# The first load halved, a bias handled later, and products that nobody reads

**Profiler page.** The page is one execution under the profiler, slowest core; times in us unless marked ns, Lnnn a source line. Parts: engine busy times, 40 slices in busy tenths (PEclk is TensorE's granted clock), DMA queues, the critical chain, the costliest instruction groups (busy, mean ns, idle before and its releaser), DMA issues.

```text
span 434.0 us, 5612 instructions
## 1 busy us (share of the span) xinstructions
PE 366.4 (84%) x1639; PEld 241.8 (56%) x1639; DVE 235.1 (54%) x885; ACT 147.7 (34%) x350; POOL 165.4 (38%) x250
## 2 busy tenths in 40 slices
PE   5999999899997980114899999999999999999930
PEld 4788886567775650003438566474756657464620
DVE  2555553787888888878663736513130311059450
ACT  1433332444685885330031120403112030347600
POOL 0310043001567884001703542436344243564853
PEclk9999999999999995555699999999999999999985
DMA  8945544500132554900301452515433272689641
GB/s 270 302 137 171 168 145 147 178 0 2 49 123 100 194 170 148 11 0 2 87 12 52 88 116 63 76 51 109 120 84 48 53 138 69 113 280 373 219 163 48
DMA packets 49630, 50.75 MB, mean 117 GB/s; under 512 B 12137, under 2 KB 42562, under 8 KB 49602
## 3 DMA queue, kind: packets, MB, share of 16 engines
q1 hardware_dynamic: 43650, 40.32, 31.6%
q0 software_dynamic: 5952, 10.10, 11.6%
HBM read 32.97 MB, written 17.43 MB: 116 GB/s over the span
## 4 chain that ended last, share of the span: by engine, by line
PE 62%; DVE 12%; POOL 11%; issue 6%; DMA 4%; ACT 1%; POOLq 0%; SPq 0%; DVEq 0%; ACTq 0%
PE ps L816 16%; PE ps L785 15%; PE ps L615 7%; PE ps L623 6%; PE ps L599 6%; PE ps L757 3%; PE ps L693 3%; POOL rstd L1412 3%; DVE qexp L1031 2%; PE ps L706 2%; PE ps L772 1%; DMA out<-h_all 1%; DMA heads<-ysum,idx 1%; POOL ysum L1465 1%; POOL xg L1458 1%
## 5 line engine op out<-in xcount | busy, mean ns | idle before, releaser
L816 PE MATMUL ps<-wdn_s,ht_all 128*128 128x256 f32 (+1 forms) x384 | 95.4, 394 | 0.0
L785 PE MATMUL ps<-xgt,wup_s 128*128 128x512 f32 (+1 forms) x192 | 88.0, 610 | 0.1
L816 PEld LDWEIGHTS ps<-wdn_s,ht_all 128*128 128x128 f32 (+1 forms) x384 | 67.7, 189 | 25.0 <-issue 18.4
L1360 ACT ACTIVATE ht_all<-ps,bup_s 128x512 f32<-128x512 f32 (+1 forms) x48 | 33.0, 687 | 122.6 <-PE ps L785 122.6
L1458 POOL DMA_INDIRECT xg<-table,idx x32 | 32.4, 1013 | 89.8 <-DVE idx L1158 46.4
L785 PEld LDWEIGHTS ps<-xgt,wup_s 128*128 128x128 f32 (+1 forms) x192 | 33.3, 182 | 48.0 <-issue 48.0
L1465 POOL DMA_INDIRECT ysum<-yb,idx x24 | 40.6, 1693 | 46.5 <-DVE yb L1190 41.0
L1190 DVE TENSOR_SCALAR yb<-ps,gate 128x256 f32<-128x256 f32 x24 | 11.6, 484 | 55.7 <-PE ps L816 55.7
L599 PE MATMUL ps<-wqkv_s,heads 128*128 128x264 f32 x128 | 33.8, 413 | 5.9 <-DMA heads<-xt 5.2
L706 PE MATMUL ps<-wp_s,turned 128*128 128x264 f32 x128 | 33.7, 385 | 0.0
L599 PEld LDWEIGHTS ps<-wqkv_s,heads 128*128 128x128 f32 x128 | 26.1, 205 | 11.0 <-issue 6.2
(11 more groups left out here) (191 smaller groups left out, 526.4 us busy)
## 6 DMA issues: line engine op xcount, KB each, us to landing
wdn_s<-wdn SPq DMA_DIRECT2D x8, 640.0 KB
heads<-xt SPq DMA_DIRECT2D x8, 512.0 KB, 3.8
h_all<-x SPq DMA_DIRECT2D x8, 512.0 KB, 5.1
ht_all<-xtq SPq DMA_DIRECT2D x8, 512.0 KB, 3.6
table<-x SPq DMA_DIRECT2D x32, 128.0 KB, 1.7
ysum<-x SPq DMA_DIRECT2D x32, 128.0 KB, 1.8
h_all<-ysum SPq DMA_DIRECT2D x8, 512.0 KB, 8.7
out<-h_all SPq DMA_DIRECT2D x8, 512.0 KB, 5.2
```

The source lines that it names most:

```text
L785: mm = pe.matmul(ps[0:width, f % 2, :], wup_s[:, c, f * P:f * P + width], xgt[:, c, :], start=(c == 0), stop=(c == C - 1))
L816: mm = pe.matmul(ps[:, bank, 0:D], mid[0:rows_, f, j * P:(j + 1) * P], wdn_s[0:rows_, f, :], start=(f == 0), stop=(f == FT - 1))
L1360: act.activation(mid[0:width, f, :], ps[0:width, f % 2, :], ACT.Silu, bias=bup_s[0:width, e // GS, f:f + 1]).then_inc(s_mid, 1)
```

**Starting point.**

- three runs (us): 437.48, 437.6, 438.69; median 437.6
- profiled execution (us): 435.77, span of the core 434.0
- TensorE busy: 366.4 us, 84% of the span
- VectorE / ScalarE / GpSimd busy: 54% / 34% / 38%
- mean granted TensorE clock: 0.925 of full speed
- chain of waits, largest parts: TensorE 62%, VectorE 12%, GpSimd 11%

**Task.**

```python
qkv = jnp.einsum('bnd,ed->bne', H, W_qkv) + b_qkv
q, k, v = (qkv[0], qkv[1], qkv[2])         # after a reshape to 16 heads
k = _phi(k)                                # elu(k) + 1
kv = jnp.einsum('bhnd,bhnv->bhdv', k, v)
k1 = k.sum(axis=2)
...
out = jnp.einsum('bnd,ed->bne', out, W_proj) + b_proj
mu = out.mean(axis=-1, keepdims=True)
```

**Patch.** Four edits, all in the start.

1. The transposed block 0 is loaded in two halves of 256 tokens (HALVES). The first has a semaphore of its own, s_begin; the second signals s_ring[0], for which TensorE's second pair now waits.
2. `rw` is loaded in two parts: the keys' bias (columns 0 to 255, semaphore s_bk) between the two halves, the remaining 776 columns behind the blocks 0 and 1. VectorE waits for s_bk before its first pair.
3. The work on the projection bias becomes two functions: `center`, with the wait for s_rows, behind VectorE's step of the third pair, and `split` behind that of the fourth.
4. Before it waits for the key weights, TensorE does six products (STARTS) of the tile `ones` with itself into the last PSUM bank, which nothing reads. They wait for GpSimd's memset of that tile.

```diff
+HALVES = BLK // 2
+STARTS = 6
...
-            sp.dma_start(ht_ring[:, 0], xt_t[:, :, 0:BLK]).then_inc(s_ring[0], 16)
-            sp.dma_start(rw[:], rows).then_inc(s_rows, 16)
+            sp.dma_start(ht_ring[:, 0, :, 0:HALVES], xt_t[:, :, 0:HALVES]).then_inc(s_begin, 16)
+            sp.dma_start(rw[:, R_BK:R_BK + D], rows[:, R_BK:R_BK + D]).then_inc(s_bk, 16)
+            sp.dma_start(ht_ring[:, 0, :, HALVES:BLK], xt_t[:, :, HALVES:BLK]).then_inc(s_ring[0], 16)
             sp.dma_start(h_all[:, 0:TB, 0:D], x_t[:, 0:TB, :]).then_inc(s_h[0], 16)
             load_block(0, 1)
+            sp.dma_start(rw[:, R_BK + D:R_ALL], rows[:, R_BK + D:R_ALL]).then_inc(s_rows, 16)
             sp.dma_start(cs[:], cst).then_inc(s_wts, 16)
...
                 if has(kind, j, 0):
-                    if j % 2 == 0:
+                    if kind == "first" and j == 0:
+                        pe.wait_ge(s_begin, 16)
+                    elif kind == "first" and j == 1:
+                        pe.wait_ge(s_ring[0], 16)
+                    elif j % 2 == 0:
                         pe.wait_ge(s_ring[j // 2], 16 * i + 16)
...
+            pe.wait_ge(s_cw, 1)
+            for _ in range(STARTS):
+                pe.matmul(ps[:, 7, 0:P], ones[:], ones[:], start=True, stop=True)
             pe.wait_ge(s_keyw, 16)
             pe.wait_ge(s_ones, 1)
             pair_steps(pe, keys)
...
+            def center():
+
+                dve.wait_ge(s_rows, 16)
...
+            def split():
...
+                if kind == "first" and j == 2:
+                    center()
+                if kind == "first" and j == 3:
+                    split()
                 if kind in ("loop", "last"):
                     double(4 * i + (j - 4))
...
-            dve.wait_ge(s_rows, 16)
-
-            dve.memset(bp_parts[:, D:D + E], 0.0).then_inc(s_parts, 1)
-            dve.tensor_reduce(bp_sum[:], rw[:, R_BP:R_BP + D], AX.X, ALU.add).then_inc(s_center, 1)
...
+            dve.wait_ge(s_bk, 16)
             pair_steps(dve, keys)
```

More of the change, by code:

```diff
@@ L274, in build @@
         s_keyw = sem("s_keyw")
+        s_begin = sem("s_begin")
+        s_bk = sem("s_bk")
         s_rows = sem("s_rows")
@@ L846, in _ @@
             dve.sem_inc(s_kx, 2)
+            def center():
+                dve.wait_ge(s_rows, 16)
+                dve.memset(bp_parts[:, D:D + E], 0.0).then_inc(s_parts, 1)
+                dve.tensor_reduce(bp_sum[:], rw[:, R_BP:R_BP + D], AX.X, ALU.add).then_inc(s_center, 1)
+                dve.wait_ge(s_center, 1)
+                dve.tensor_scalar(bp_mean[:], bp_sum[:], 1.0 / D, None, ALU.mult).then_inc(s_center, 1)
+                dve.wait_ge(s_center, 2)
+                dve.tensor_scalar(rw[:, R_BP:R_BP + D], rw[:, R_BP:R_BP + D], bp_mean[:, 0:1], None, ALU.subtract).then_inc(s_center, 1)
+                dve.wait_ge(s_center, 3)
+                dve.tensor_copy(bp_parts[:, 0:D], rw[0:PARTS * 32, R_BP:R_BP + D]).then_inc(s_parts, 1)
+            def split():
+                done = 2
+                for part in range(1, PARTS):
+                    at = slice(32 * part, 32 * part + 32)
+                    src = rw[at, R_BP:R_BP + D]
+                    for _ in range(part):
+                        dve.wait_ge(s_parts, done)
+                        dve.tensor_tensor(bp_left[at, :], src, bp_parts[at, 0:D], ALU.subtract).then_inc(s_parts, 1)
+                        dve.wait_ge(s_parts, done + 1)
+                        dve.tensor_copy(bp_parts[at, 0:D], bp_left[at, :]).then_inc(s_parts, 1)
+                        src = bp_left[at, :]
+                        done += 2
             def keys(i, j, kind):
```

**Effect.** The edit saved 0.51% of the run time.

| | before | after |
|---|---|---|
| median of eight runs (us) | 437.6 (434.9 to 439.19) | 435.54 (433.9 to 437.24) |
| ratio, 95% interval | | 0.9949, 0.9925 to 0.9974 |
| profiled execution (us), span | 435.77, 434.0 | 434.87, 433.1 |

A forecast was written before the change was run, and what follows sets the result against it. The prediction took load waits, then TensorE alone to 63.9 us, as the bound. Fifth pair 19.75 to 18.75 gives 1.0 us: profiled 435.77 to 434.8, plus 1.8 to the median, 436.6; range 434.9 to 438.1.

The forecast's parts named there:

- The third block: Input load for TensorE's fifth pair: still lands at 18.5, so that pair starts at 18.75 instead of 19.75; chance 0.40.
- The terms of the start: Key stage start: first product 4.55, bias addition near 8.2, third pair between 9.5 and 11.1.
- The half block: First input load: 256 KB instead of 512 lands at 4.3, first product at 4.55, 0.63 us earlier.
- The issue: Third block's load: two added issues put its issue at 13.95; 0 taken for it, at worst 0.95 us.
- The issue decides: Rival: added issues push the third block to 19.45, fifth pair to 19.7; gain 0.1, 437.5 us; chance 0.18.
- The unread products: TensorE before the first input: 12 records, 2.4 us, reaching to 3.4, hidden before 4.3; may bring the clock.
- the sum that I had left open: TensorE's start with early clock rise: sixteen records in about 3.5 us, third pair near 9.5, fifth 16.5.
- The sum: Whole kernel: fifth pair's 1.0 us arrives whole; profiled 435.77 becomes 434.8, plus 1.8 to the median, 436.6.
- fifth pair 1.0 earlier: TensorE's fifth pair of tiles in the key stage: starts at 18.75 instead of 19.75, a gain of 1.0 us.
- TensorE decides: Rival: third block lands near 17, fifth pair starts between 17 and 18.15; gain 2.2, 435.4 us; chance 0.32.
- the case that I forecast: Third block's load decides: it lands at 18.5, TensorE waits before its fifth pair; 436.6 us, chance 0.40.
- A cover: VectorE's gap before the fifth pair: 2.27 us of splitting fits 2.37 idle; some 3 us more are free.

The follow-up runs named there:

- no_starts: Changed kernel without its six unread products (STARTS = 0): 434.81 us, ratio 0.9924 to the kernel before.
- after_pieces: Changed kernel with GpSimd's cast into iotas cut into 16 instructions: 434.79 us, ratio 0.9949 to the kernel before.
- bias_only_pieces: Changed kernel with the cast in 16 instructions, without half block and unread products, on another chip: 435.57 us, ratio 0.9936 to the kernel before.
- after_again: Changed kernel once more, unedited, beside the kernel before: 435.54 us, ratio 0.9934.
- early_third: Changed kernel with the loads the key stage doesn't use (1,049 KB) issued behind the third block: 434.85 us, ratio 0.9926 to the kernel before.
- before_again: Kernel before, unedited, one execution for a second profile: 439.43 us.
- before_pieces: Kernel before with only GpSimd's cast into iotas cut into 16 instructions of 256 columns: 436.15 us, ratio 0.9976 to the kernel before.
- old_bias: Changed kernel with bias rows loaded whole and projection bias centred and split ahead of the pairs, as before: 435.78 us, ratio 0.9954 to the kernel before.
- batch 2: Second group of experiments, run on one chip together with the kernel before, which took 437.62 us over 27 runs.
- batch 1: First group of experiments, run on one chip together with the kernel before, which took 437.63 us over 19 runs.

**Why the prediction was right, and where it fell short.**

- **The place was right.** The third block is the wait that took over: 18.74 landed, 18.86 started, against 18.5 and 18.75 predicted. It showed in the changed kernel's first profile, in no_starts, in after_pieces and in bias_only_pieces, not in after_again, where block and TensorE were ready together at 18.1, and went in early_third when that load was issued first.
- **The terms of the start.** First product 4.48 (4.55 predicted), first bias addition 8.54 (8.2), third pair behind the second without a wait. The half block was worth 0.70 at the first product (5.18 to 4.48); that it brings anything at the fifth pair is not shown.
- **The issue.** Its 0.95 did not come: the block was issued at 13.12 in place of 12.99. The stream held up the issues ahead of it, so that two more hardly counted (the last small load was issued at 12.10, before at 12.04). The prediction set the stream against the issue as the cause of the landing; the runs don't separate them. In the nine profiles in which the weights stand ahead of this block it took 5.5 to 5.7 us from issue to landing, whether issued at 12.56 or at 13.89, and the last of these, bias_only_pieces, has the late fifth pair of the case *The issue decides*.
- **The unread products** took 2.93 us (2.4 estimated) and were hidden. That they bring the clock's rise forward, the sum that I had left open by the Trainium skill's "TensorE: Matmul & The Clock Gate", section "What's actually happening", no run shows: the first 24 records took 7.31 to 8.51 us with them, in six profiles, and 7.23 and 8.16 without, in two.
- **The sum was too small.** 1.0 was predicted, 2.06 measured (1.1 to 3.3). The step that failed is the last of *The sum*: from one profiled execution, 1.8 us below the median, I took that it differs from the others by scatter and not in kind. Two things were particular to it. Its fifth pair was early, so the term "fifth pair 1.0 earlier" was too small: it starts at 19.75, 20.39 and 20.21 in before, before_again and before_pieces, and at 18.86, 18.23, 18.50 and 18.50 in after, after_again, no_starts and after_pieces, on average 1.6 earlier. And the cast came 0.10 us behind the key instruction, where in before_again it came first and cost 1.40 us of TensorE's time: the lock-out is a term that the sum lacked. How much of the median it makes is loosely known. Cutting the cast took 1.47 off the median of before (0.1 to 2.0), and old_bias gained 1.85 with the cast whole.
- **Luck.** 435.54 lies 0.1 from the time of the case *TensorE decides* (435.4) and 1.1 below the 436.6 of the case that I forecast, whose wait the profile shows. The mechanism was right for the first microsecond; that the time fell into the range I owe to its width and not to the sum.
- **A cover that was thinner than I wrote.** The splitting was to fit VectorE's gap with 0.1 us to spare and 3 us behind it. It fits alone; beside GpSimd's cast one of its conversions took 3.73 us, and TensorE stood 1.59. I had named GpSimd's bp_col as waiting for the last small load, and not looked at what runs behind it.

That the cast holds VectorE off is shown by the order of starts in before, before_again, after_again and early_third, by the ends, and by the cut. In before, before_again, after, no_starts, early_third and old_bias a key instruction started during the cast, at six different distances from its end, and each ended 0.54 to 0.55 us after the cast did. In before the cast itself, second by 0.10 us, took 4.05 us in place of 3.59. Beside the pieces no key instruction took more than 0.95 us. The Trainium skill, "SBUF — State Buffer", section "SBUF: two separate sides", gives the mechanism: VectorE and GpSimd share a port pair that is locked for a whole instruction, whichever comes first, against VectorE's instructions in a two-port mode or, if GpSimd's instruction reads SBUF, with two SBUF inputs. The trace agrees: the additions from PSUM (line 895 at 21.38, 0.69 us) passed during the cast, the key instruction with two SBUF inputs did not. The conversion that was held in after_again has one SBUF input; in which mode it ran no trace here shows.

Still open: how much of the scatter is the clock. Runs whose mean granted clock was 0.928 or more had medians of 437.08 for before, 435.68 for before_pieces and 434.53 for after_pieces in batch 2; the others lie 1.2 to 2.4 us higher. At the higher clock, then, the cut shows 1.40 and the start 1.15, so in that batch the clock alone is not the rest. But the split was made after the fact and its groups are small (9, 4 and 7 runs); in batch 1 the five such runs of before have a median of 436.06.

**What to carry to other kernels.**

Before a start is made earlier, follow the first load that comes after it: bytes that were not taken from ahead of a load leave it where it was. And when one profiled execution lies far from the median of the runs, look for two instructions of different engines that start within a tenth of a microsecond of each other; a second profile of the same kernel can tell whether their order matters.

**What was not expected of the hardware.**

- A GpSimd cast of 3.59 us kept a VectorE instruction with two SBUF inputs from ending for its whole length (4.02 us in place of 0.70), and a conversion from f32 to bf16 as well (3.73 in place of 0.28). Beside sixteen shorter casts such instructions took at most 0.95 and 0.53.
- The granted clock fell to its lower level for some 3.5 us between 72 and 83 us in four of the thirteen profiles, three times behind at least 5.8 us without any idle time of TensorE; from the first query product on, these four took 1.0 to 2.8 us longer than the nine others.
